# The halo of a DTW sweep step as a first element of the scan, with an immediate initial value

**Profile.** How to read it: one execution, slowest core, us unless ns; L and a number is a source line. 1 busy time by engine, 2 the same in 40 slices (tenths; PEclk the granted TensorE clock), 3 DMA queues, 4 the chain that set the end, 5 groups by cost and what they waited for, 6 DMA issues and landing times.

```text
span 252.4 us, 3307 instructions
## 1 busy us (share of the span) xinstructions
PE 200.7 (79%) x841; PEld 139.9 (55%) x841; DVE 208.0 (82%) x877; ACT 123.8 (49%) x226; POOL 36.8 (15%) x29
## 2 busy tenths in 40 slices
PE   7940565675675777890789899999999899999974
PEld 2640443453453536650337457788787678878852
DVE  2873799998999999888789757868899998899974
ACT  3240053455766463396018379855554465555640
POOL 7000000000000000000920100003533040222322
PEclk9995559798699999999559999999999999999999
DMA  6045579621121112100000000041364140511101
GB/s 214 0 135 117 87 290 397 199 64 41 32 64 52 42 35 63 50 1 0 4 0 0 0 0 3 1 130 42 122 200 142 40 125 8 162 42 42 61 22 42
DMA packets 13749, 19.37 MB, mean 77 GB/s; under 512 B 1812, under 2 KB 9236, under 8 KB 13476
## 3 DMA queue, kind: packets, MB, share of 16 engines
q1 hardware_dynamic: 13556, 18.64, 24.0%
q10 hardware_dynamic: 176, 0.54, 0.6%
HBM read 15.27 MB, written 3.83 MB: 76 GB/s over the span
## 4 chain that ended last, share of the span: by engine, by line
DVE 43%; PE 42%; issue 4%; DMA 4%; ACT 2%; SPq 2%; POOLq 1%; ACTq 0%; DVEq 0%; POOL 0%
DVE ring L818 13%; PE bank L1177 9%; PE bank L1179 9%; PE bank L1178 9%; DVE ring L812 7%; DVE mring L810 7%; PE bank L1051 4%; DMA Dk<-dist_dram 3%; DVE act L978 3%; DVE act_lo L992 3%; DVE lab L860 2%; DVE junk L872 2%; DVE DT L795 2%; SPq L465 2%; PE bank L1160 1%
## 5 line engine op out<-in xcount | busy, mean ns | idle before, releaser
L1089 PE MATMUL bank<-ring,c 128*128 128x256 f32 (+2 forms) x80 | 27.9, 435 | 35.1 <-DVE ring L818 35.1
L818 DVE TENSOR_TENSOR_SCAN ring<-mring,ring,Dk 128x32 f32<-128x32 f32 x141 | 40.1, 284 | 1.7 <-DMA Dk<-dist_dram 1.6
L601 ACT ACTIVATE K<-bank,c 128x256 f16<-128x256 f32 (+2 forms) x40 | 17.6, 508 | 48.3 <-PE bank L1090 48.3
L703 ACT ACTIVATE silu<-bank 128x512 f32<-128x512 f32 x42 | 25.0, 599 | 33.1 <-PE bank L1179 33.1
L1089 PEld LDWEIGHTS bank<-ring,c 128*128 128x128 f32 x80 | 15.2, 214 | 45.3 <-DVE ring L818 31.7
L978 DVE TENSOR_TENSOR act<-silu,bank 128x512 f32<-128x512 f32 x42 | 28.7, 686 | 10.8 <-ACT silu L703 8.5
L992 DVE TENSOR_TENSOR act_lo<-act,act_hi 128x512 fp32r<-128x512 f32 x42 | 34.8, 830 | 0.2 <-ACT act_hi L709 0.2
L1177 PE MATMUL bank<-xT_hi,gu_hi 128*128 128x512 f32 x84 | 34.1, 407 | 0.8 <-DVE act L983 0.8
L1179 PE MATMUL bank<-xT_hi,gu_lo 128*128 128x512 f32 x84 | 33.4, 398 | 0.0
L1178 PE MATMUL bank<-xT_lo,gu_hi 128*128 128x512 f32 x84 | 33.2, 395 | 0.0
L810 DVE TENSOR_TENSOR mring<-ring 128x32 f32<-128x32 f32 x142 | 27.3, 192 | 5.9
(11 more groups left out here) (164 smaller groups left out, 338.9 us busy)
## 6 DMA issues: line engine op xcount, KB each, us to landing
score_wide<-score_dram SPq DMA_DIRECT2D x16, 256.0 KB, 3.2
gu_w<-w_gu SPq DMA_DIRECT2D x1, 2688.0 KB, 11.6
sign_dram<-K SPq DMA_DIRECT2D x16, 128.0 KB, 1.7
dn_w<-w_down SPq DMA_DIRECT2D x1, 1344.0 KB, 15.9
score_mix<-score_dram SPq DMA_DIRECT2D x8, 160.0 KB, 3.3
dist_dram<-DT SPq DMA_DIRECT2D x4, 256.0 KB, 2.4
Dk<-dist_dram SPq DMA_DIRECT2D x8, 128.0 KB
masks<-sign_dram SPq DMA_DIRECT2D x15, 64.0 KB
```

The lines of the kernel that those rows point to most:

```text
L703: nc.scalar.activation(silu[:, v % 2, :], bank[v % 2][:], ACT.Silu).then_inc(silu_ready, 1)
L818: nc.vector.tensor_tensor_scan(out=ring[:, u, 1:LANE_COLS + 1], data0=mring[:, u, :], data1=Dk[:, :, t], initial=halo, op0=ALU.min, op1=AL ...
L1089: mm(dst, ident, left, start=True, stop=False)
```

**Timings so far.**

- median of 3 runs: 257.12 us
- the profiled execution's own time: 254.41 us
- its span in the profile: 252.4 us
- VectorE busy: 208.0 us (82%)
- TensorE busy: 200.7 us (79%)
- ScalarE busy: 123.8 us (49%)
- chain of waits, share of the span: VectorE / TensorE: 43% / 42%
- chain of waits: scan, shuffle, minimum of the sweep: 13%, 7%, 7%
- first scan of the sweep starts: 22.54 us
- last scan of the sweep starts: 102.89 us
- TensorE busy from 60 to 100 us (within the sweep): 28.75 of 40 us
- VectorE's waits for `Dk` loads: 6.9 us, the longest 5.3

**Computes.**

```python
D = _pairwise_euclidean(small, large)          # 256 x 256 per batch item
def row_step(prev_row, d_row):
    first = d_row[0] + prev_row[0]
    def col_step(left, inp):
        d_ij, up, diag = inp
        r = d_ij + jnp.minimum(jnp.minimum(up, left), diag)
        return (r, r)
    _, rest = lax.scan(col_step, first, (d_row[1:], prev_row[1:], prev_row[:-1]))
...
_, (i_idx, j_idx, valid) = lax.scan(step, init, None, length=L)   # backtrack
x = x + jnp.tanh(g_xattn[0]) * aligned
x = x + jnp.tanh(g_ffn[0]) * experts(layernorm(x))
```

**Change tried.**

`ring` keeps its 33 columns, `mring` and `Dk` grow from 32 to 33. The shuffle writes the halo into column 0 of `mring` instead of `ring`; column 0 of `Dk` holds zeros. The scan runs over 33 elements, its initial value is the constant `FAR` (1e30), and its first result, min(FAR, halo) + 0, is the halo, which lands in column 0 of `ring`. Three small VectorE instructions ahead of the sweep prepare the zeros and the first step's corner.

```diff
-        Dk = sb("Dk", [P, LANE_COLS, STEPS])
+        Dk = sb("Dk", [P, LANE_COLS + 1, STEPS])
-        mring = sb("mring", [P, RING, LANE_COLS])
+        mring = sb("mring", [P, RING, LANE_COLS + 1])
...
-            return Dk[lane:P:SLOT, :, LAG * lane:LAG * lane + P], src
+            return Dk[lane:P:SLOT, 1:LANE_COLS + 1, LAG * lane:LAG * lane + P], src
...
-            nc.gpsimd.memset(Dk[:], FAR).then_inc(cleared, 1)
+            nc.gpsimd.memset(Dk[:, 1:LANE_COLS + 1, :], FAR).then_inc(cleared, 1)
...
             nc.vector.memset(ring[:], FAR).then_inc(ring_clear, 1)
+            nc.vector.memset(Dk[:, 0, :], 0.0).then_inc(ring_clear, 1)
+            nc.vector.memset(mring[:, 0, 0:1], FAR).then_inc(ring_clear, 1)
...
+            dve.wait_ge(ring_clear, 3)
+            dve.wait_ge(c32_in, 16)
+            nc.vector.tensor_copy(ring[:, RING - 1, 0:1], c32[:, C_FIRST:C_FIRST + 1]).then_inc(corner_ready, 1)
...
                 if t == 0:
-                    dve.wait_ge(ring_clear, 1)
-                    dve.wait_ge(c32_in, 16)
+                    dve.wait_ge(corner_ready, 1)
                 else:
                     dve.wait_ge(sweep, base)
-                nc.vector.tensor_tensor(out=mring[:, u, :], in0=ring[:, before, 0:LANE_COLS],
+                nc.vector.tensor_tensor(out=mring[:, u, 1:LANE_COLS + 1], in0=ring[:, before, 0:LANE_COLS],
                                         in1=ring[:, before, 1:LANE_COLS + 1], op=ALU.min).then_inc(sweep, 1)
-                nc.vector.stream_shuffle(out=ring[:, (u + 1) % RING, 0:1], in_=ring[:, before, LANE_COLS:LANE_COLS + 1],
+                nc.vector.stream_shuffle(out=mring[:, (u + 1) % RING, 0:1], in_=ring[:, before, LANE_COLS:LANE_COLS + 1],
                                          mask=mask).then_inc(sweep, 1)
                 if t % LAG == 0 and t // LAG < LANES:
                     dve.wait_ge(lane_in[t // LAG], 16)
                 dve.wait_ge(sweep, base + 1)
-                halo = c32[:, C_FIRST:C_FIRST + 1] if t == 0 else ring[:, u, 0:1]
-                nc.vector.tensor_tensor_scan(out=ring[:, u, 1:LANE_COLS + 1], data0=mring[:, u, :],
-                                             data1=Dk[:, :, t], initial=halo, op0=ALU.min, op1=ALU.add)\
+                nc.vector.tensor_tensor_scan(out=ring[:, u, :], data0=mring[:, u, :],
+                                             data1=Dk[:, :, t], initial=FAR, op0=ALU.min, op1=ALU.add)\
                     .then_inc(sweep, 1)
...
-                for plane, other in enumerate((mring[:, s:s + n, :], ring[:, s:s + n, 1:LANE_COLS + 1])):
+                for plane, other in enumerate((mring[:, s:s + n, 1:LANE_COLS + 1], ring[:, s:s + n, 1:LANE_COLS + 1])):
```

More of the change, by code:

```diff
@@ L312, in build @@
         cleared = sem("cleared")
-        ring_clear = sem("ring_clear")
+        ring_clear, corner_ready = sem("ring_clear"), sem("corner_ready")
         dve_step = sem("dve_step")
```

**Predicted.** The prediction took the sweep, where the change acts, as bound by VectorE's serial chain: 257.1 - 7.0 (128 steps at 0.055 us) + 0.3 (TensorE's queue, stores of signs) = 250.4 us, range 248.6 to 253.2 us.

**Effect.** The kernel now needs 3.1% less time.

After the change the kernel takes 248.38 us, the median of 4 runs (247.02 to 249.32), against 256.33 us for the kernel before in the same comparison (255.37 to 257.32): a ratio of 0.9685 with a 95% interval of 0.962 to 0.9751, so 3.1% faster, or 8 us. The two profiled executions differ by less: 252.4 us of span before, 246.5 after.

The account below looks back on a forecast made before the run.

Parts of the forecast that it names:

- the starting time: The whole kernel's time before the change, from which the prediction's sum started: 257.1 us.
- the price of the operand: In each sweep step's scan, the per-partition initial value costs about 62 ns; 55 ns a step was taken, 7.0 us over 128 steps.
- the allowance for the sweep's end: Near the sweep's end, 0.3 us added for TensorE's queue and the stores of signs.
- The sweep is bound by VectorE's own serial chain: In the sweep, a step takes 0.55 us from minimum to minimum; a shorter scan shortens the step by as much.
- The long scan: The 256-element scan with an immediate, 694 ns; with 62 ns assumed for the operand, it gave 2.1 ns an element.
- The first 14 steps: Start of the sweep, paced by the lanes' arrival: 9.67 us where 14 steps of 0.55 us are 7.7; no gain.
- The strongest way to the other side: In each step, the initial value's fetch hides under the shuffle; time stays about 257.4 us (within 1%: chance 0.08).

**Why the prediction was right in its mechanism and too high in its time.**

The kernel became faster because the scan in each step of the sweep no longer reads its initial value as a [128, 1] operand: the scan went from 284 to 227 ns, the step from 0.55 to 0.49 us, and the sweep's 127 steps from step 14 on became 7.4 us shorter. With that operand put back, and all else of the change kept, the kernel took 256.04 us, as long as before (ratio 1.0029, 0.9994 to 1.0063). With nothing but the operand replaced by a constant in the kernel before, which leaves the halo out of the scan, it took 247.43 us (ratio 0.9722, 0.9655 to 0.9789).

The prediction was 250.4 us, with a range of 248.6 to 253.2. The time, 248.38 us, lies 0.2 us under the range. The term of the sum that put it there is the starting time, 257.12 us, which was too high; the price of the operand was also taken too low, and the allowance for the sweep's end too high.

- The sweep is bound by VectorE's own serial chain, so that a shorter scan shortens the step by as much: right. The scan's record fell by 57 ns and the step by 58. TensorE, ScalarE and the stores of signs followed the faster sweep.
- The price of the operand, read from two other instructions (748 ns with a per-partition scalar, 686 without): right at about 60 ns. That these two are of different kinds was a risk, which the run with a constant in the minimum removes for 32 elements (193 ns for either kind). The long scan was called an agreement, but it was no check: the price was put in and 2.1 ns an element came out, and any other price would have given some other figure. The experiments bore it out: 2 ns for the 33rd element, 59 ns for the operand. The sum had then used 55 ns, a little less in case the scan's start should not follow in full. It followed, and the term measured 58 ns a step, 0.4 us more over the sweep.
- The first 14 steps give nothing: right. Step 14 started at 32.23 us instead of 32.21, and VectorE's waits for the distances grew from 6.9 to 7.5 us.
- 0.3 us for TensorE's queue and the stores near the sweep's end: too much. Of the 7.4 us gained at the last scan, 7.3 were still there when the backtrack began and 7.5 at the router's choice.
- The strongest way to the other side, the operand's fetch hidden under the shuffle: wrong in this kernel. The scan's start stayed 0.11 us behind the shuffle's in the traces before and after, and when the operand was put into the minimum instead, the kernel took 255.28 us, against 248.09 with a constant in the same place.
- The starting time, the term that was mis-sized most: the sum started from 257.12 us, the median of three runs that reached from 255.54 to 257.32, while the profiled execution of the same kernel had taken 254.41. One more run moved the median to 256.33, and in the comparison of the experiments, with 19 runs, it was 254.96. The first of these steps alone is 0.8 us of the 2.0 by which the prediction was too high. It also decides on which side of the range the time fell: the range's lower end lay 8.5 us under 257.12, and the measured gain is 8.0 us. Taken from 256.33, the same range would have been 247.8 to 252.4, with the time inside it.

Of the 2.0 us, 0.8 are the starting time, 0.4 the price, 0.3 the allowance. The remaining 0.5 is the difference between the 8 us of the medians and the 7.5 us that the traces show up to the router. It is not explained, and it lies within the interval of the ratio (7.5 us are a ratio of 0.971). The experiments speak for the smaller figure: with the operand moved into the minimum and with a constant there, the medians are 7.2 us apart (255.28 and 248.09), and the kernel before with a constant in the scan was 7.5 us under the kernel before (247.43 and 254.96).

The Trainium skill, in the page "VectorE: DVE Perf Modes", section "The TRN2 errata", gives an fp32 `tensor_tensor` of N elements (N + 151) cycles at 0.96 GHz, checked there at 512 and 2048 elements; for 32 elements that is an estimate of 191 ns, and the trace has 193. Its page "DVE: opcode table, instruction layouts, handler registers and perf-mode slots", section "Datapath and trigger behaviour", says that the built-in `tensor_tensor_scan` runs at half throughput. With the same fixed part for a scan, both together give an estimate of (2 x 33 + 151) / 0.96 = 226 ns for the new scan and 224 ns for one of 32 elements; the traces have 227 and 225, and they agree. By this estimate from the two pages, 60 of the 284 ns of the scan before belonged neither to its elements nor to the fixed part of such an instruction; the experiments put 59 ns of them on the operand.

**What to carry to other kernels.**

In a chain of short dependent VectorE instructions, count the [128, 1] operands: here each one cost 59 ns, as much as 28 elements of the scan at 2.1 ns each, and in both places of the chain where it was tried it lengthened every step by as much. A value that differs by partition can, as here, ride as one more element of a stream that is read anyway, at 2 ns, with an immediate in the operand's place. To price such an operand before building anything, look in the profile for two instructions of one shape, one with it and one without; here that gave 62 ns, 3 more than was measured. And let the range hold the spread of the starting kernel's own runs, not only the doubt in the terms.

**What the runs showed that was not expected.**

- The price of a [128, 1] operand on VectorE was nearly the same in the pairs of instructions compared: 59 ns in the scan at equal length (286 and 227 ns with 33 elements, 284 and 225 with 32), 59 ns in a `scalar_tensor_tensor` of 32 elements, 62 ns between the 512-element one of the kernel before (748 ns) and a `tensor_tensor` of that shape (686 ns). Between these lengths it hardly changed, and it was the same for an operand written in the step before and for zeros written ahead of the whole sweep.
- A `scalar_tensor_tensor` with an immediate cost the same 193 ns as the plain `tensor_tensor` at 32 elements: the second operation in it was free.
- In one execution TensorE's granted clock fell to 1.2 GHz for about 3.4 us, from about 151 us on, in the middle of a stage in which TensorE is recorded as busy without a gap, and the span was 1.6 us longer for it. Five other traces with the same stage show no such dip. Two single profiled executions differed in their spans by 5.9 us where the sweep alone had gained 7.4; only the look at each stage's length and clock told the two apart.
